# The typed transform of a graph kernel's table stage: halves of 64 rows, queries in two halves, blocks written out

## The chip, the cores and the metric

The kernel runs on one core of one Trainium2 chip. Its engines are TensorE (PE for matmuls, PEld for weight loads), VectorE (DVE), ScalarE (ACT), GpSimd (POOL) and SyncE (SP), which issues most DMAs. The metric is the device time of one execution in microseconds (us); lower is better. The kernel before takes 4958.95 us, the median of three runs (4952.76 to 4963.79).

## The reference

Two layers of a graph transformer over 6250 nodes (128 features, 8 heads of 16) and 206250 edges, sorted by target, with 3 node types and 6 edge types; then a residual and a layer norm. One layer, cut to what matters here:

```python
k = typed_linear(x, ntype, Wk)      # a 128x128 matrix for each node type
q = typed_linear(x, ntype, Wq)
v = typed_linear(x, ntype, Wv)
for t in range(ET):                 # 6 edge types, one 16x16 matrix for each head and type
    kw += where(etype == t, einsum('ehd,hdo->eho', k[src], Watt[:, t]), 0)
    mv += where(etype == t, einsum('ehd,hdo->eho', v[src], Wmsg[:, t]), 0)
a = sum(kw * q[dst], -1) * pri.T[etype] / sqrt(16)     # then a softmax over each target's edges
h = segment_sum(mv * attn, dst)
```

The kernel does not transform each edge. It makes a table that holds, for each node and each of the 6 edge types, the transformed key and the transformed value, and each edge then fetches one row of it. Since the matrix of a type is a separate 16x16 for each head, the 128x128 matrix of one type, `bd`, is block-diagonal: no product couples features 0 to 63 (heads 0 to 3) with features 64 to 127 (heads 4 to 7).

## The kernel before, in words

Each layer has three stages, one after the other: `tables` (the stage that the change touches), `edges` and `node_out`. A stage ends when all engines have finished it. `prepare` runs once, ahead of the first layer.

`tables` works on 25 blocks of 256 nodes (NBLK, NB), with the features on the 128 partitions. Each engine has its own program, in order; semaphores tie them.

- DVE `mask` (L421) makes three copies of a block's node features, in each of which the nodes of the other types are zero. There is one buffer, so the masks of block b+1 wait until the projections of block b are done (L439).
- PE projects (L463, L467): keys and values of the whole block, 3 matmuls each that add up over the types, into one bank; then the queries, 6 matmuls, into another. All 128 rows of the array are used.
- ACT copies keys and values out of the bank into `kv_t` (L493), then the queries (L497).
- PE transforms (L477): for each half block i of 128 nodes, for keys and for values (kv), for types 0 to 2 and 3 to 5 (hf), one matmul on 128 rows with 384 columns into one of four banks. That is 8 matmuls to a block. A bank is written again only after its copy of the half block before is done (L474, L476).
- ACT copies the key banks (L503) and DVE the value banks (L430) into `rows`, 3 types by 128 features at a time.
- SP writes the queries (L401) and then, for each half block, 768 KB of the table (L404). The buffers `rows[:, i]` are used again when the table's transfer has landed.

In the trace each of these fp32 matmuls is two records, each with its weight load ahead of it: 12 records for keys and values, 12 for queries, 16 for the transform of a block. The first of a matmul's two loads carries the wait on a semaphore, its second record the count for others.

The first block is written out; blocks 1 to 24 are a loop on each engine (DVE: 1 to 23, and the last written out).

The stage `edges` also holds matmuls on few rows: L762 spreads 8 rows over 128, between the 128-row matmuls of L740. Nothing there is changed.

Of the kernel before, what the change touches and what calls it, by code (L numbers as in the profile page):

```python
# [28 lines left out]
P = 128  # L29
# [18 lines left out]
NB = 256  # L48
# [314 lines left out]
def tables(nc, l, s, banks, x_t, acc, ntype_b, Wk, Wq, Wv, pri, Watt, Wmsg, table, queries):  # L363

    HALF = ET // 2 * D
    with ExitStack() as ctx:
        def sb(name, shape, dt=F32):
            return ctx.enter_context(nc.sbuf_tensor(f"tab_{name}_{l}", shape, dt))
# [13 lines left out]

        def load_transform(eng, i, a):
            eng.wait_ge(s["bd_zero"], l + 1)
# [4 lines left out]
        with nc.Block() as block:  # L389
            @block.sync  # L390
            def _(sp):
                for w, a in ((wk, Wk), (wv, Wv), (wq, Wq)):
                    sp.dma_start(w[:, :, :], a[l].rearrange("t k n -> k t n")).then_inc(s["w_in"], 16)
                with nc.allow_non_contiguous_dma(reason="48 values"):
                    sp.dma_start(prior[:, :], pri[l].rearrange("h (a t) -> h a t", a=1).to_broadcast([H, HD, ET])).then_inc(s["w_in"], 16)
                load_transform(sp, 0, Watt)
                with sp.Fori(0, NBLK) as b:
                    for i in range(2):
                        if i == 0:
                            sp.wait_ge(s["q_sb"], (blocks(b) + 1))  # L400
                            sp.dma_start(queries[bass.ds(b * NB, NB), :].rearrange("(i p) f -> p i f", p=P), q_rows[:, :, :]).then_inc(s["query_out"], 16)  # L401
                        sp.wait_ge(s["evac_act"], blocks(b) * 4 + 2 * (i + 1))
                        sp.wait_ge(s["evac_dve"], blocks(b) * 4 + 2 * (i + 1))
                        sp.dma_start(table[bass.ds(b * (NB * ET) + i * (P * ET), P * ET), :].rearrange("(p t) f -> p (t f)", t=ET),  # L404
                                     rows[:, i, :, :, :].rearrange("p t k f -> p (t k f)")).then_inc(s["table_out"][i], 16)
                sp.wait_ge(s["query_out"], (l + 1) * NBLK * 16)
                for i in range(2):
                    sp.wait_ge(s["table_out"][i], (l + 1) * NBLK * 16)

            @block.gpsimd  # L410
            def _(pool):
                pool.memset(bd[:, :, :, :], 0.0).then_inc(s["bd_zero"], 1)
                pool.memset(acc[:, :], 0.0).then_inc(s["acc_zero"], 1)

            @block.vector
            def _(dve):
                v = nc.vector

                def mask(b):
                    for t in range(NT):  # L420
                        v.scalar_tensor_tensor(masked[:, t, :], ntype_b[:, bass.ds(b * NB, NB)], float(t), x_t[:, bass.ds(b * NB, NB)],  # L421
                                               ALU.is_equal, ALU.mult).then_inc(s["masked"], 1)

                def evac(b):
                    for i in range(2):
                        for hf in range(2):
                            dve.wait_ge(s["tables_mm"], blocks(b) * 8 + (i * 4 + 2 + hf + 1))
                            if hf == 0:
                                yield i
                            v.tensor_copy(rows[:, i, 3 * hf:3 * hf + 3, 1, :], tab_ps[2 + hf][:, 0:HALF].rearrange("p (t f) -> p t f", f=D)).then_inc(s["evac_dve"], 1)  # L430
# [6 lines left out]
                def block_of(b, more, reuse):  # L437
                    if more:
                        dve.wait_ge(s["kvq_done"], (blocks(b) + 1))  # L439
                        mask(b + 1)  # L440
                    for i in evac(b):
                        if reuse:
                            dve.wait_ge(s["table_out"][i], (blocks(b) * 16))

                block_of(0, True, l > 0)
                with dve.Fori(1, NBLK - 1) as b:
                    block_of(b, True, True)
                block_of(NBLK - 1, False, True)

            @block.tensor  # L450
            def _(pe):
                t_ = nc.tensor
                pe.wait_ge(s["w_in"], 16 * loads * (l + 1))
                pe.wait_ge(s["bd_scaled"], l + 1)

                def block_of(b, reuse):
                    pe.wait_ge(s["masked"], (blocks(b) + 1) * NT)
                    if reuse:
                        pe.wait_ge(s["q_sb"], blocks(b))
                        pe.wait_ge(s["kv_sb"], blocks(b))  # L460
                    for i, w in enumerate((wk, wv)):
                        for t in range(NT):
                            last = t_.matmul(kv_ps[:, i * NB:(i + 1) * NB], w[:, t, :], masked[:, t, :], start=(t == 0), stop=(t == NT - 1))  # L463
                    last.then_inc(s["tables_kv"], 1)
                    for i in range(2):
                        for t in range(NT):
                            last = t_.matmul(q_ps[:, i * D:(i + 1) * D], masked[:, t, i * P:(i + 1) * P], wq[:, t, :], start=(t == 0), stop=(t == NT - 1))  # L467
                    last.then_inc(s["kvq_done"], 1)
                    pe.wait_ge(s["kv_sb"], (blocks(b) + 1))
                    for i in range(2):  # L470
                        for kv in range(2):
                            for hf in range(2):
                                if i == 1:
                                    pe.wait_ge(s["evac_dve" if kv else "evac_act"], blocks(b) * 4 + (hf + 1))  # L474
                                elif reuse:
                                    pe.wait_ge(s["evac_dve" if kv else "evac_act"], blocks(b) * 4 - 2 + (hf + 1))  # L476
                                t_.matmul(tab_ps[2 * kv + hf][:, 0:HALF], kv_t[:, kv, i * P:(i + 1) * P],  # L477
                                          bd[:, kv, 3 * hf:3 * hf + 3, :].rearrange("p t f -> p (t f)"), start=True, stop=True).then_inc(s["tables_mm"], 1)

                block_of(0, l > 0)  # L480
                with pe.Fori(1, NBLK) as b:
                    block_of(b, True)

            @block.scalar
            def _(act):
                a = nc.scalar
                load_transform(act, 1, Wmsg)

                def block_of(b, reuse):
                    act.wait_ge(s["tables_kv"], (blocks(b) + 1))  # L490
                    if reuse:
                        act.wait_ge(s["tables_mm"], blocks(b) * 8)
                    a.activation(kv_t[:, :, :], kv_ps[:, :].rearrange("p (k n) -> p k n", k=2), ACT.Copy).then_inc(s["kv_sb"], 1)  # L493
                    act.wait_ge(s["kvq_done"], (blocks(b) + 1))
                    if reuse:
                        act.wait_ge(s["query_out"], (blocks(b) * 16))
                    a.activation(q_rows[:, :, :], q_ps[:, 0:2 * D].rearrange("p (i f) -> p i f", i=2), ACT.Copy).then_inc(s["q_sb"], 1)  # L497
                    for i in range(2):
                        for hf in range(2):
                            act.wait_ge(s["tables_mm"], blocks(b) * 8 + (i * 4 + hf + 1))  # L500
                            if hf == 0 and reuse:
                                act.wait_ge(s["table_out"][i], (blocks(b) * 16))
                            a.activation(rows[:, i, 3 * hf:3 * hf + 3, 0, :], tab_ps[hf][:, 0:HALF].rearrange("p (t f) -> p t f", f=D), ACT.Copy).then_inc(s["evac_act"], 1)  # L503

                block_of(0, l > 0)
                with act.Fori(1, NBLK) as b:
                    block_of(b, True)


def edge_semaphores(sem):  # L510
# [689 lines left out]
```

## Time and profile before

| what | value |
|---|---|
| median of three runs | 4958.95 us (4952.76 to 4963.79) |
| the profiled execution, first to last instruction (span) | 4957.6 us |
| PE busy, share of the span | 4010.1 us, 81% |
| PEld, DVE | 3555.9 us, 3522.8 us |
| ACT, POOL | 3203.9 us, 3174.5 us |
| matmul records of the typed transform (L477) | 800, of 486 ns each |
| granted TensorE clock, mean over the span | 0.906 of full speed |

The span is what the profiled execution shows of its own time; it lies 1.35 us below the median of the timed runs. Shares of busy time are means over stages with different limits, so the table stage has to be read by itself, from its own stretches. A matmul record's duration is longer than its step to the next one, since matmuls are pipelined: the step is what a stream of them costs.

### The profile page before, as it was taken

To read this page: it belongs to the slowest core of one execution; us is meant where nothing else is said; L and a number is where in the kernel's file an instruction comes from. 1 tells how busy PE (TensorE), PEld (TensorE's weight loads), DVE (VectorE), ACT (ScalarE), POOL (GpSimd) and SP (SyncE) were. 2 spreads that over 40 slices of the span, in tenths; PEclk is the share of its full clock that TensorE was granted. 3 is DMA by queue.
4 is the path that set the end of the run, shared out by engine and by line. 5 is a ranking of instruction groups with operands and counts; after the bars stand their busy time and mean duration, and the time that the engine had idled before them with its cause. 6 is when DMAs were issued, how large, how long until landed. Compare 5 with 4: busy or idle time off the path is not lost. (4 is left out here: it accounts for less than half of the span.)

```text
span 4957.6 us, 127351 instructions
## 1 busy us (share of the span) xinstructions
PE 4010.1 (81%) x27570; PEld 3555.9 (72%) x27570; DVE 3522.8 (71%) x12411; ACT 3203.9 (65%) x7488; POOL 3174.5 (64%) x3460
## 2 busy tenths in 40 slices
PE   4978888888788788888899787888888888788876
PEld 3767777777777777777667677777777777777765
DVE  2327777777777777778733577777777777777777
ACT  2337777777777777777323577777777777777761
POOL 1037777777777777777100777777777777777750
PEclk7988999999999998999899889999989999999988
DMA  5456666666666666666134666666666666666641
GB/s 163 185 199 186 195 192 192 192 190 190 191 191 190 192 193 189 192 194 192 24 152 185 202 186 194 195 193 193 194 193 191 192 191 191 193 192 192 194 126 52
DMA packets 743148, 896.36 MB, mean 181 GB/s; under 512 B 125402, under 2 KB 597070, under 8 KB 742222
## 3 DMA queue, kind: packets, MB, share of 16 engines
q0 software_dynamic: 155136, 423.83, 30.5%
q1 hardware_dynamic: 585422, 464.57, 30.2%
q14 instruction: 637, 5.22, 0.3%
q8 instruction: 161, 2.64, 0.2%
q10 hardware_dynamic: 1792, 0.10, 0.0%
HBM read 795.86 MB, written 92.18 MB: 179 GB/s over the span
## 5 line engine op out<-in xcount | busy, mean ns | idle before, releaser
L631 POOL DMA_INDIRECT edge_kv<-kv_table,edge_ix x3232 | 3111.0, 963 | 963.8 <-issue 902.4
L753 PE MATMUL bank<-edge_onehot,edge_msg 128*128 128x128 f32 x6464 | 985.0, 308 | 104.9 <-DVE edge_msg L829 104.0
L838 DVE TENSOR_TENSOR acc<-acc,bank 128x128 f32 x3232 | 920.5, 285 | 187.1 <-PE bank L758 52.5
L651 ACT ACTIVATE edge_dist<-ramp,edge_ix 128x128 bf16<-128x128 f32 x3232 | 1021.8, 390 | 0.0
L753 PEld LDWEIGHTS bank<-edge_onehot,edge_msg 128*128 128x128 f32 x6464 | 885.9, 216 | 133.7 <-issue 93.2
L724 PE MATMUL bank<-edge_spread,edge_qw 128*128 128x128 f32 x6464 | 932.3, 290 | 32.0 <-DMA edge_qw<-queries 21.0
L740 PE MATMUL bank<-edge_prod,head_sum 128*128 128x128 f32 x6464 | 914.9, 293 | 0.3
L724 PEld LDWEIGHTS bank<-edge_spread,edge_qw 128*128 128x128 f32 x6464 | 843.3, 204 | 52.0 <-ACT edge_spread L665 23.1
L740 PEld LDWEIGHTS bank<-edge_prod,head_sum 128*128 128x128 f32 x6464 | 819.9, 202 | 18.3 <-DVE edge_prod L822 0.7
L732 PE MATMUL bank<-ident,edge_kv 128*128 128x128 f32 x3232 | 528.5, 289 | 276.2 <-DMA edge_kv<-kv_table,edge_ix 274.6
L829 DVE TENSOR_TENSOR edge_msg<-edge_kv,edge_wts_e 128x512 f32<-128x512 f32 x808 | 506.8, 689 | 233.2 <-ACT edge_wts_e L703 232.9
L661 ACT ACTIVATE edge_dist_s<-edge_pl,lane 128x512 bf16<-128x512 bf16 x808 | 572.9, 709 | 126.8 <-issue 108.6
L671 ACT ACTIVATE edge_qe<-bank 128x512 f32<-128x512 f32 x808 | 475.8, 589 | 246.4 <-PE bank L724 239.0
L822 DVE TENSOR_TENSOR edge_prod<-bank,edge_qe 128x512 f32<-128x512 f32 x808 | 553.1, 685 | 107.8 <-PE bank L732 77.0
L732 PEld LDWEIGHTS bank<-ident,edge_kv 128*128 128x128 f32 x3232 | 391.6, 148 | 319.8 <-DMA edge_kv<-kv_table,edge_ix 318.4
L665 ACT ACTIVATE edge_spread<-edge_dist_s 128x512 f32<-128x512 bf16 x808 | 509.1, 630 | 59.5 <-issue 34.5
L654 ACT ACTIVATE edge_onehot<-edge_dist 128x512 f32<-128x512 bf16 x808 | 509.3, 630 | 25.6
L616 POOL COPY edge_ix<-edge_ix 128x16 int32 (+1 forms) x202 | 42.9, 212 | 472.3 <-POOLq L389 471.6
L703 ACT ACTIVATE edge_wts_e<-bank 128x128 f32<-128x128 f32 x202 | 56.1, 278 | 437.6 <-PE bank L800 434.3
L758 PE MATMUL bank<-edge_ends,head_sel 128*8 128x32 f32 x808 | 94.3, 201 | 297.5 <-DVE edge_ends L879 230.8
L758 PEld LDWEIGHTS bank<-edge_ends,head_sel 128*8 128x8 f32 x808 | 39.4, 88 | 362.1 <-DVE edge_ends L879 259.5
L477 PE MATMUL bank<-tab_bd,tab_kv_t 128*128 128x384 f32 x800 | 266.3, 486 | 0.0
(136 smaller groups left out, 3762.5 us busy)
## 6 DMA issues: line engine op xcount, KB each, us to landing
edge_qw<-queries SPq DMA_DIRECT2D x3232, 64.0 KB
edge_pl<-places SPq DMA_DIRECT2D x202, 512.0 KB
kv_table<-tab_rows SPq DMA_DIRECT2D x100, 768.0 KB, 3.3
edge_kv<-kv_table,edge_ix POOLq DMA_INDIRECT x3232
edge_em<-edge_masks SPq DMA_DIRECT2D x202, 192.5 KB
queries<-tab_q_rows SPq DMA_DIRECT2D x50, 128.0 KB, 1.8
edge_tm<-tile_masks SPq DMA_DIRECT2D x202, 4.0 KB
ntype_i<-in_node_type SPq DMA_DIRECT2D x1, 3125.0 KB, 11.6
```

The source lines that it names most:

```text
L631: pool.indirect_dma_start(kv[ch.tri][:, j, :], None, table[:, :], bass.IndirectOffsetOnAxis(ap=ix[ch.tri][:, j:j + 1], axis=0)).then_inc(s ...
L651: last = a.activation(dist[q % 2][:, k, :], ramp[:, :], ACT.Abs, bias=rel[:, j:j + 1], scale=-1.0)
L654: a.activation(onehot[ch.par][:, q * QT:(q + 1) * QT, :], dist[q % 2][:, :, :], ACT.Relu, bias=1.0, scale=-1.0).then_inc(s["onehot"], 1)
L661: a.activation(dist_s[q % 2][:, :], pl[ch.par][:, q * QT * TE:(q + 1) * QT * TE], ACT.Abs, bias=lane[:, 0:1]).then_inc(s["spread_dist"], 1)
L665: a.activation(spread[q % 2][:, :, :].rearrange("p k e -> p (k e)"), dist_s[q % 2][:, :], ACT.Relu, bias=1.0, scale=-1.0).then_inc(s["spre ...
L724: last = t_.matmul(qe_ps[q % 2][:, k * TE:(k + 1) * TE], qw[ch.par][:, q * QT + k, :], spread[q % 2][:, k, :], start=True, stop=True)
L732: last = t_.transpose(kt_ps[q % 2][:, k * TE:(k + 1) * TE], kv[ch.tri][:, q * QT + k, 0:D], ident[:, :])
L740: last = t_.matmul(scores_t(ch), head_sum[:, P - H - H * j:2 * P - H - H * j], prod[q % 2][:, k * TE:(k + 1) * TE], start=(j == 0), stop=( ...
L753: last = t_.matmul(ag_ps[q % 2][:, k * TE:(k + 1) * TE], msg[:, q * QT + k, :], onehot[ch.par][:, q * QT + k, :], start=True, stop=True)
L822: v.tensor_tensor(prod[q % 2][:, :], kt_ps[q % 2][:, :], qe[q % 2][:, :], ALU.mult).then_inc(s["products"], 1)
L829: v.tensor_tensor(msg[:, q * QT:(q + 1) * QT, :].rearrange("p k (h d) -> p k h d", h=H), kv[ch.tri][:, q * QT:(q + 1) * QT, D:2 * D].rearr ...
L838: v.tensor_tensor(acc[:, bass.ds(at[j], TE)], acc[:, bass.ds(at[j], TE)], ag_ps[q % 2][:, k * TE:(k + 1) * TE], ALU.add).then_inc(s["added ...
```

## The change

- The transform's two halves hf are no longer types 0 to 2 and 3 to 5 on all 128 rows, but all 6 types on rows 0 to 63 and on rows 64 to 127 (`r`): as `bd` is block-diagonal, 64 rows of weights and 64 features of each type are all that is needed. Each matmul still has 384 columns (6 types by 64) and its own bank; their number is unchanged.
- The copies of ACT and DVE write 6 types by 64 features at a time instead of 3 by 128 (`typed`).
- The queries of a half block are projected ahead of that half block's transform: keys and values, queries 0, transform 0, queries 1, transform 1.
- The masks have two buffers; DVE makes the masks of block b+2 after the copies of block b.
- SP writes the table's first half ahead of the queries; ACT copies the queries between the copies of the two half blocks.
- All 25 blocks are written out on PE, DVE and ACT instead of a loop; SP keeps its loop.

```diff
-        masked = sb("masked", [P, NT, NB])
+        masked = [sb(f"masked{i}", [P, NT, NB]) for i in range(2)]
+        HP = P // 2
+        def typed(hf, i):
+            return rows[:, i, :, :, hf * HP:(hf + 1) * HP]
...
                     for i in range(2):
-                        if i == 0:
-                            sp.wait_ge(s["q_sb"], (blocks(b) + 1))
-                            sp.dma_start(queries[...], q_rows[:, :, :]).then_inc(s["query_out"], 16)
                         sp.wait_ge(s["evac_act"], blocks(b) * 4 + 2 * (i + 1))
                         sp.wait_ge(s["evac_dve"], blocks(b) * 4 + 2 * (i + 1))
                         sp.dma_start(table[...], rows[:, i, :, :, :]...).then_inc(s["table_out"][i], 16)
+                        if i == 0:
+                            sp.wait_ge(s["q_sb"], (blocks(b) + 1))
+                            sp.dma_start(queries[...], q_rows[:, :, :]).then_inc(s["query_out"], 16)
...
+                    if b >= 2:
+                        dve.wait_ge(s["kvq_done"], blocks(b) - 1)
...
-                            v.tensor_copy(rows[:, i, 3 * hf:3 * hf + 3, 1, :], tab_ps[2 + hf][:, 0:HALF]...)
+                        v.tensor_copy(typed(hf, i)[:, :, 1, :], tab_ps[2 + hf][:, 0:HALF]...)
...
-                block_of(0, True, l > 0)
-                with dve.Fori(1, NBLK - 1) as b:
-                    block_of(b, True, True)
-                block_of(NBLK - 1, False, True)
+                mask(1)
+                for b in range(NBLK):
+                    evac(b, 0)
+                    evac(b, 1)
+                    if b + 2 < NBLK:
+                        mask(b + 2)
...
+                def query(b, i):
+                    if i == 0 and blocks(b) > 0:
+                        pe.wait_ge(s["q_sb"], blocks(b))
+                    for t in range(NT):
+                        last = t_.matmul(q_ps[:, i * D:(i + 1) * D], masked[b % 2][:, t, i * P:(i + 1) * P], wq[:, t, :], ...)
+                    if i == 1:
+                        last.then_inc(s["kvq_done"], 1)
+                def transform(b, i):
+                    if i == 0:
+                        pe.wait_ge(s["kv_sb"], blocks(b) + 1)
+                    for kv in range(2):
+                        for hf in range(2):
+                            r = slice(hf * HP, (hf + 1) * HP)
+                            done = blocks(b) * 4 + (hf + 1) - 2 * (1 - i)
+                            wait(pe, s["evac_dve" if kv else "evac_act"], done)
-                                t_.matmul(tab_ps[2 * kv + hf][:, 0:HALF], kv_t[:, kv, i * P:(i + 1) * P],
-                                          bd[:, kv, 3 * hf:3 * hf + 3, :]..., start=True, stop=True).then_inc(s["tables_mm"], 1)
+                            t_.matmul(tab_ps[2 * kv + hf][:, 0:HALF], kv_t[r, kv, i * P:(i + 1) * P], bd[r, kv, :, r],
+                                      start=True, stop=True).then_inc(s["tables_mm"], 1)
-                with pe.Fori(1, NBLK) as b:
-                    block_of(b, True)
+                for b in range(NBLK):
+                    project(b)
+                    query(b, 0)
+                    transform(b, 0)
+                    query(b, 1)
+                    transform(b, 1)
...
+                for b in range(NBLK):
+                    act.wait_ge(s["tables_kv"], blocks(b) + 1)
+                    wait(act, s["tables_mm"], blocks(b) * 8)
+                    a.activation(kv_t[:, :, :], ...).then_inc(s["kv_sb"], 1)
+                    evac(b, 0)
+                    act.wait_ge(s["kvq_done"], blocks(b) + 1)
+                    wait(act, s["query_out"], blocks(b) * 16)
+                    a.activation(q_rows[:, :, :], ...).then_inc(s["q_sb"], 1)
+                    evac(b, 1)
```

## Rows read from the trace of the kernel before

**Rows 1.** The page: span and instructions, then busy us (share) xinstructions of each engine.
```profile
span 4957.6 us, 127351 instructions
...
PE 4010.1 (81%) x27570; PEld 3555.9 (72%) x27570; DVE 3522.8 (71%) x12411; ACT 3203.9 (65%) x7488; POOL 3174.5 (64%) x3460
```

**Rows 2.** Layers 0 and 1: stretch, length; busy PE PEld DVE ACT POOL; clock, DMA share, GB/s.
```profile
90.00:296.00 206.00, 206.00 (x908) 151.06 (x908) 75.02 (x158) 66.12 (x135) 0.00 (x0) 1.00 0.48 189
...
2500.00:2730.00 230.00, 228.06 (x998) 166.63 (x997) 81.96 (x172) 73.65 (x150) 0.00 (x0) 0.99 0.47 182
```

**Rows 3.** The same view: one block, then its keys and values, its queries, its transform.
```profile
156.35:165.44 9.09, 9.09 (x41) 6.66 (x40) 3.32 (x8) 2.95 (x6) 0.00 (x0) 1.00 0.48 187
...
156.35:158.94 2.59, 2.59 (x13) 2.28 (x12) 0.68 (x2) 0.00 (x0) 0.00 (x0) 1.00 0.76 306
158.94:160.28 1.34, 1.34 (x13) 1.33 (x12) 0.00 (x0) 0.60 (x1) 0.00 (x0) 1.00 0.83 330
160.28:165.44 5.16, 5.16 (x18) 3.05 (x17) 2.65 (x6) 2.35 (x5) 0.00 (x0) 1.00 0.25 91
```

**Rows 4.** Timeline of that block: start us, us, engine line op names xcount [idle before].
```profile
158.94 1.50 PE L467 MATMUL bank<-tab_wq,tab_masked 128*128 128x128 f32 x12
159.23 0.60 ACT L493 ACTIVATE tab_kv_t<-bank 128x512 f32<-128x512 f32 x1 [3.47 <-PE bank L463]
...
160.28 5.33 PE L477 MATMUL bank<-tab_bd,tab_kv_t 128*128 128x384 f32 x16
...
161.13 0.49 ACT L503 ACTIVATE tab_rows<-bank 128x384 f32<-128x384 f32 x1
...
162.51 1.11 DVE L430 COPY tab_rows<-bank 128x384 f32<-128x384 f32 x2 [0.80 <-PE bank L477]
```

**Rows 5.** Groups by line, layer 0, 92 to 310 us: count, busy us, mean ns.
```profile
L477 PE MATMUL bank<-tab_bd,tab_kv_t 128*128 128x384 f32 x385 | 128.3, 486 | 0.0
...
L430 DVE COPY tab_rows<-bank 128x384 f32<-128x384 f32 x96 | 53.4, 558 | 59.0 <-PE bank L477 56.8
L503 ACT ACTIVATE tab_rows<-bank 128x384 f32<-128x384 f32 x97 | 47.6, 491 | 44.5 <-PE bank L477 42.0
```

**Rows 6.** Timelines of PE and PEld in stage edges, around two records on 8 rows.
```profile
1180.66 0.28 PE L740 MATMUL bank<-edge_prod,head_sum 128*128 128x128 f32 x1
...
1180.87 0.40 PE L762 MATMUL bank<-edge_sides,head_rep 8*128 8x32 f32 x2
...
1180.87 0.29 PEld L762 LDWEIGHTS bank<-edge_sides,head_rep 8*128 8x128 f32 x2
...
1181.00 0.27 PE L762 MATMUL bank<-edge_sides,head_rep 8*128 8x32 f32 x1
1181.20 1.05 PE L740 MATMUL bank<-edge_prod,head_sum 128*128 128x128 f32 x7
```

**Rows 7.** Timeline of PE, first matmuls of the first three blocks of layer 0.
```profile
81.43 2.90 PE L463 MATMUL bank<-tab_masked,tab_wk 128*128 128x256 f32 x6 [44.86 <-DVE tab_bd L434]
...
92.72 1.46 PE L463 MATMUL bank<-tab_masked,tab_wk 128*128 128x256 f32 x6
...
101.81 1.46 PE L463 MATMUL bank<-tab_masked,tab_wk 128*128 128x256 f32 x6
```

**Rows 8.** DMA issues: count, KB each, median us from issue to landing.
```profile
kv_table<-tab_rows SPq DMA_DIRECT2D x100, 768.0 KB, 3.3
```

**Rows 9.** Timeline of the stage's end in layer 0 and the start of stage edges.
```profile
305.72 5.33 PE L477 MATMUL bank<-tab_bd,tab_kv_t 128*128 128x384 f32 x16
...
310.44 1.20 DVE L430 COPY tab_rows<-bank 128x384 f32<-128x384 f32 x2 [1.38 <-PE bank L477]
315.63 0.35 SPq L595 DMA_DIRECT2D edge_pl<-places  x1
```

More of the change, by code:

```diff
@@ L398, in _ @@
                     for i in range(2):
-                        if i == 0:
-                            sp.wait_ge(s["q_sb"], (blocks(b) + 1))
-                            sp.dma_start(queries[bass.ds(b * NB, NB), :].rearrange("(i p) f -> p i f", p=P), q_rows[:, :, :]).then_inc(s["query_out"], 16)
                         sp.wait_ge(s["evac_act"], blocks(b) * 4 + 2 * (i + 1))
@@ L405, in _ @@
                                      rows[:, i, :, :, :].rearrange("p t k f -> p (t k f)")).then_inc(s["table_out"][i], 16)
+                        if i == 0:
+                            sp.wait_ge(s["q_sb"], (blocks(b) + 1))
+                            sp.dma_start(queries[bass.ds(b * NB, NB), :].rearrange("(i p) f -> p i f", p=P), q_rows[:, :, :]).then_inc(s["query_out"], 16)
                 sp.wait_ge(s["query_out"], (l + 1) * NBLK * 16)
@@ L419, in mask, with evac @@
                 def mask(b):
+                    if b >= 2:
+                        dve.wait_ge(s["kvq_done"], blocks(b) - 1)
                     for t in range(NT):
-                        v.scalar_tensor_tensor(masked[:, t, :], ntype_b[:, bass.ds(b * NB, NB)], float(t), x_t[:, bass.ds(b * NB, NB)],
+                        v.scalar_tensor_tensor(masked[b % 2][:, t, :], ntype_b[:, b * NB:(b + 1) * NB], float(t), x_t[:, b * NB:(b + 1) * NB],
                                                ALU.is_equal, ALU.mult).then_inc(s["masked"], 1)
[L424 to L430, printed above, removed]
+                def evac(b, i):
+                    for hf in range(2):
+                        dve.wait_ge(s["tables_mm"], blocks(b) * 8 + (i * 4 + 2 + hf + 1))
+                        if hf == 0 and blocks(b) > 0:
+                            dve.wait_ge(s["table_out"][i], blocks(b) * 16)
+                        v.tensor_copy(typed(hf, i)[:, :, 1, :], tab_ps[2 + hf][:, 0:HALF].rearrange("p (t f) -> p t f", f=HP)).then_inc(s["evac_dve"], 1)
                 mask(0)
@@ L435, in _ @@
                                        ALU.mult, ALU.mult).then_inc(s["bd_scaled"], 1)
[L437 to L443, printed above, removed]
-                block_of(0, True, l > 0)
-                with dve.Fori(1, NBLK - 1) as b:
-                    block_of(b, True, True)
-                block_of(NBLK - 1, False, True)
+                mask(1)
[4 more added lines that the diff above has]
+                        mask(b + 2)
             @block.tensor
@@ L454, in _, with project @@
                 pe.wait_ge(s["bd_scaled"], l + 1)
-                def block_of(b, reuse):
+                def project(b):
                     pe.wait_ge(s["masked"], (blocks(b) + 1) * NT)
-                    if reuse:
-                        pe.wait_ge(s["q_sb"], blocks(b))
+                    if blocks(b) > 0:
                         pe.wait_ge(s["kv_sb"], blocks(b))
@@ L462, in block_of @@
                         for t in range(NT):
-                            last = t_.matmul(kv_ps[:, i * NB:(i + 1) * NB], w[:, t, :], masked[:, t, :], start=(t == 0), stop=(t == NT - 1))
+                            last = t_.matmul(kv_ps[:, i * NB:(i + 1) * NB], w[:, t, :], masked[b % 2][:, t, :], start=(t == 0), stop=(t == NT - 1))
                     last.then_inc(s["tables_kv"], 1)
-                    for i in range(2):
-                        for t in range(NT):
-                            last = t_.matmul(q_ps[:, i * D:(i + 1) * D], masked[:, t, i * P:(i + 1) * P], wq[:, t, :], start=(t == 0), stop=(t == NT - 1))
@@ L468, in block_of @@
[L468 to L476, printed above, removed]
-                                t_.matmul(tab_ps[2 * kv + hf][:, 0:HALF], kv_t[:, kv, i * P:(i + 1) * P],
-                                          bd[:, kv, 3 * hf:3 * hf + 3, :].rearrange("p t f -> p (t f)"), start=True, stop=True).then_inc(s["tables_mm"], 1)
@@ L480, in _ @@
-                block_of(0, l > 0)
-                with pe.Fori(1, NBLK) as b:
-                    block_of(b, True)
+                def query(b, i):
+                    if i == 0 and blocks(b) > 0:
+                        pe.wait_ge(s["q_sb"], blocks(b))
+                    for t in range(NT):
+                        last = t_.matmul(q_ps[:, i * D:(i + 1) * D], masked[b % 2][:, t, i * P:(i + 1) * P], wq[:, t, :], start=(t == 0), stop=(t == NT - 1))
+                    if i == 1:
+                        last.then_inc(s["kvq_done"], 1)
@@ new lines, in transform @@
+                def transform(b, i):
+                    if i == 0:
+                        pe.wait_ge(s["kv_sb"], blocks(b) + 1)
+                    for kv in range(2):
+                        for hf in range(2):
+                            r = slice(hf * HP, (hf + 1) * HP)
[3 more added lines that the diff above has]
+                                      start=True, stop=True).then_inc(s["tables_mm"], 1)
@@ L487, in _, with evac @@
                 load_transform(act, 1, Wmsg)
[L489 to L492, printed above, removed]
+                def evac(b, i):
+                    for hf in range(2):
+                        act.wait_ge(s["tables_mm"], blocks(b) * 8 + (i * 4 + hf + 1))
+                        if hf == 0 and blocks(b) > 0:
+                            act.wait_ge(s["table_out"][i], blocks(b) * 16)
+                        a.activation(typed(hf, i)[:, :, 0, :], tab_ps[hf][:, 0:HALF].rearrange("p (t f) -> p t f", f=HP), ACT.Copy).then_inc(s["evac_act"], 1)
+                for b in range(NBLK):
+                    act.wait_ge(s["tables_kv"], blocks(b) + 1)
+                    wait(act, s["tables_mm"], blocks(b) * 8)
                     a.activation(kv_t[:, :, :], kv_ps[:, :].rearrange("p (k n) -> p k n", k=2), ACT.Copy).then_inc(s["kv_sb"], 1)
-                    act.wait_ge(s["kvq_done"], (blocks(b) + 1))
-                    if reuse:
-                        act.wait_ge(s["query_out"], (blocks(b) * 16))
+                    evac(b, 0)
+                    act.wait_ge(s["kvq_done"], blocks(b) + 1)
+                    wait(act, s["query_out"], blocks(b) * 16)
                     a.activation(q_rows[:, :, :], q_ps[:, 0:2 * D].rearrange("p (i f) -> p i f", i=2), ACT.Copy).then_inc(s["q_sb"], 1)
[L498 to L507, printed above, removed]
+                    evac(b, 1)
 def edge_semaphores(sem):
```

## The prediction

> **What bounds the kernel now.** First the page: PE is busy 81% of the span, but DVE, ACT and POOL are at 64 to 71% too [rows 1], so the share doesn't say what a change in one stage is worth. The change touches only the table stage, so second the busy time by stretch: over 206.00 us of the stage in layer 0 PE is busy 206.00, at the full granted clock, while DVE is busy 75.02 and ACT 66.12; in layer 1 it is 228.06 of 230.00 [rows 2]. Third the same view for one block: 9.09 us, all of them PE's: 2.59 for keys and values, 1.34 for queries, 5.16 for the typed transform; DVE needs 3.32, ACT 2.95, and DMA is busy for 0.48 of it, 4.4 us [rows 3]. The reader is to see that PE streams without a gap and that no other engine needs half of a block's time. Fourth the stage's ends: block starts lie 11.29 us apart once and then 9.09 [rows 7], and stage edges begins at 315.63, some 4 us after DVE's last copy [rows 9]. The stages follow each other, so what PE saves or loses in one block moves the end 50 times (25 blocks, 2 layers).
>
> **The change, part by part.**
>
> *The transform.* Its 16 records take 15 steps and a last record, 5.33 us with 0.486 for the last [rows 4, 5], so a step is 0.323; 16 of them are the 5.16. After the change there are still 16 records of 384 columns; each matmul only uses 64 rows. No row here shows two matmuls on different rows side by side. The bounds: if they don't overlap, a half block still takes 8 steps, 2.58; if the two of a pair run wholly together, 4 steps, 1.29. Between them lies what the order of the program makes likely: a matmul is two records on the same rows and into the same bank, so its second record can't begin before the first has streamed, and records start in the order of the program in all timelines I read. Then for matmuls A, B (keys) and C, D (values) of a half block, with A and C on the lower rows: A1 at 0; A2 and B1 at 0.323; B2 and C1 at 0.646; C2 and D1; D2; the end after 5 steps, 1.61. I take this: 1.61 twice is 3.23 instead of 5.16, 1.94 less per block.
>
> *Going between 128 rows and 64.* Queries between the transforms make four such passages per block. The nearest row is the 8-row matmul among 128-row ones: its first record starts 0.21 after the record before (1180.66, 1180.87), where a 128-column record's step is 1.34/12 = 0.112; back, 0.20 (1181.00, 1181.20), and the seven records after it take 1.05, six steps in 0.77, so the first of them is 0.21 long [rows 3, 6]. By starts alone, there and back costs 0.75 where four steps are 0.45: 0.30. The first load on either side lies bare, and the 8-row records stream shorter (32 columns, a quarter of 0.112), so with 0.10 of pause and 0.10 of bare load each way it is 0.40. Lower bound nothing, if 64 rows are not treated as 8 are; I take 0.40 as the price of a kind seen, two round trips, 0.80 per block.
>
> *Half of the queries ahead of the first transform.* Before, 12 query records lie between keys and values and the transform, and cover ACT's copy `kv_t`: it starts 0.29 after the first of them and ends at 159.83; PE goes on at 160.28 [rows 4]. Now 6 records (0.67) end at 159.61, plus the 0.10 pause 159.71. ACT starts 0.04 after a matmul's modelled end (160.28+0.323+0.486 = 161.09 to 161.13 [rows 4, 5]); with as much back to PE, the transform can begin at 159.87. A new wait, 0.16 per block; none if ACT starts sooner without the loop's registers, 0.45 if PE's sequencer adds another 0.3. Behind it in PE's order stands everything, so it counts in full.
>
> *Copies, queries, masks, SP.* The copies move the same 384 columns (0.558 and 0.491 [rows 5]); with 64 in a run instead of 128 I take the same, and their cover is large: DVE 3.32 and ACT 2.95 of some 8 us, so even 50% more would hide. Bank reuse: the second half block's first matmul starts 1.61 + 0.2 + 0.67 + 0.2 = 2.68 after the first's. A completes at 0.323 + 0.52 = 0.85, ACT copies A and B by 1.9; C and D complete by 1.81, DVE is done by 2.7, and D needs that only at 2.68 + 0.97. No stall, about 0.9 in hand. The query copy on ACT now stands between two pairs of copies where it is idle. The masks come two blocks ahead, off the path. SP's table write ahead of the queries frees `rows[:, 0]`: from A's completion 2 us of copies, then 3.3 of transfer [rows 8], 5.3 in a block of 8: fits. DMA's 4.4 us per block fits as well.
>
> *Blocks written out.* PE has no idle time before its matmuls in the loop [rows 5], so dropping its branches gives nothing. Fresh code costs nothing that shows: the second block, the loop's first turn, takes the same 9.09 as later ones; the first's 11.29 is a stream begun after 44.86 idle [rows 7], which stays, with its masks of block 1 now behind PE's start.
>
> *Ends.* C and D complete nearer together, so DVE's second copy ends some 0.3 later behind PE, 0.6 for two layers.
>
> *Sum.* 2.59 + 1.34 + 3.23 + 0.80 + 0.16 = 8.12 per block, 0.97 less, times 50 is 48.5; less 0.6, 48. The span 4957.6 becomes 4909.6, with the 1.35 to the median of the runs **4911 us**. Its own range, at no price or 0.45 for waits and none or the full price of passages: 4863 to 4926.
>
> **A rule weighed.** The trace shows the second 8-row record's load beginning with the first record still ahead (1180.87 to 1181.00, two loads in 0.29 [rows 6]), so loads are covered on few rows too. The Trainium skill, TensorE: Matmul & The Clock Gate, section The mechanism, says that a weight load overlaps a matmul in flight only when their row groups differ; the row speaks against that as a general rule. By it, every second record of a matmul would wait for its own load, which is the third rival below. The Trainium skill's section Measured speedup vs the span model, on the same page (a pack takes one matmul's time and about 4 ns for each further one), would give the first rival; no trace here shows such a pack.
>
> **The rivals.**
>
> 1. *Pairs run wholly side by side.* Each pair of rows keeps its own order, a half block takes 1.29: 2.59 + 1.34 + 2.58 + 0.96 = 7.47, 81 less: 4878 us. For it: rows and banks of a pair are disjoint. Against: starts in program order. With free passages as well, 4838.
> 2. *Each load starts only when the record before it has.* Then B1 comes a load (0.11) after A2: A1 0, A2 0.32, B1 0.43, B2 0.76, C1 0.87, end 1.94: 8.77 per block, 16 less, 4943. For it: in the timelines a load starts as the record before it does [rows 6].
> 3. *A second record waits for its own load,* 0.11 bare for each matmul but pairs overlapping otherwise: a half block ends at 2.35, 9.59 per block, 25 more: 4984, slower.
> 4. *No overlap: the pairs take turns.* The place is L477's new matmul, the price the passages and the new wait with nothing against them: 5.16 + 3.93 + 0.96 = 10.05, 48 more: 5007. It decides as soon as a half block takes over 2.10. For it: no row of this trace shows any two matmuls overlapping. That the change then doesn't do what it says is this case. With bare loads too (16 of 0.11), 5095.
>
> **How the numbers follow.** Forecast 0.42, rival 1 0.18, rival 2 0.13, rival 3 0.09, rival 4 0.15, with bare loads 0.03. The range 4858 to 4986 takes in the forecast, rivals 1 to 3 and half of the cheap end, and leaves out some 2 in 10 above and below. A measurement of this kernel can tell about 0.2% (10 us) from no change. Rival 2 splits: 0.08 of it faster, 0.05 the same. Faster is 0.42 + 0.18 + 0.08, less 0.01 for passages dearer than the full price; same 0.06; slower 0.09 + 0.15 + 0.03 = 0.27.
>
> **What would show it.** The step between records of the new matmuls: two starts together every 0.32 (forecast), four records in two steps (rival 1), starts 0.32 and 0.11 apart in turn (2), or 0.32 alone (4). The step from the last query to the first 64-row record, about 0.2 where nothing is waited for; PE idle ahead of the first transform, ended by ACT's `kv_t`, about 0.16. Block starts 8.1 apart. PE should stay the engine that ends the block, with copies waiting for it. The forecast is wrong if starts lie 0.32 apart throughout, if ACT or DVE ends PE's waits at the bank reuse, or if the clock falls below 1.00 in the stage.

## The result, and the profile after

The changed kernel takes 4876.4 us (median of four runs, 4871.96 to 4882.72) against 4961.4 us for the kernel before on the same chip: a ratio of 0.9833, 95% interval 0.9819 to 0.9847, so 85 us or 1.7% faster. The forecast was 4911; the time lies inside the range and within 2 us of the first rival, 4878.

The profiled execution has a span of 4881.0 us, 76.6 less than before. The two table stages account for more than that: from the first projection to the first gather of stage edges, layer 0 took 235.3 us before (81.43 to 316.77) and 193.6 after (82.20 to 275.82), layer 1 234.8 (2498.80 to 2733.61) and 192.4 (2453.21 to 2645.59), 84.1 together. The other 7.5 us lie in stages that the change doesn't touch, above all in stage edges, which was 4.6 us shorter than before in layer 0 and 12.1 longer in layer 1 of this execution, the slowest of the four. The medians of the timed runs differ by 85. Timelines of layer 0, the first gather of the kernel before, then the first projection and the first gather of the kernel after:

```profile
316.77 1.12 POOL L631 DMA_INDIRECT edge_kv<-kv_table,edge_ix  x1 [0.93 <-POOL edge_ix L616]
...
82.20 2.90 PE L463 MATMUL bank<-tab_masked,tab_wk 128*128 128x256 f32 x6 [45.41 <-DVE tab_bd L441]
...
275.82 1.12 POOL L639 DMA_INDIRECT edge_kv<-kv_table,edge_ix  x1 [0.93 <-POOL edge_ix L624]
```

Busy time by stretch, kernel after, as in [rows 2, 3]: first the stage in either layer, then one block, and the block's parts: keys and values, queries 0, transform 0, queries 1, transform 1. Columns: stretch, length, busy of PE, PEld, DVE, ACT, POOL, clock, DMA share, GB/s.

```profile
90.00:260.00 170.00, 169.55 (x921) 118.35 (x921) 70.11 (x162) 62.71 (x139) 0.00 (x0) 1.00 0.60 231
2462.00:2640.00 178.00, 177.09 (x962) 123.49 (x960) 72.57 (x166) 65.85 (x146) 0.00 (x0) 1.00 0.60 232
...
203.02:210.41 7.39, 7.37 (x42) 5.14 (x40) 3.05 (x7) 2.72 (x7) 0.00 (x0) 1.00 0.60 231
203.02:205.72 2.70, 2.70 (x15) 2.39 (x14) 2.02 (x5) 0.33 (x1) 0.00 (x0) 1.00 1.00 380
205.72:206.56 0.84, 0.83 (x7) 0.64 (x5) 0.00 (x0) 0.60 (x1) 0.00 (x0) 1.00 1.03 419
206.56:208.05 1.49, 1.48 (x8) 0.69 (x8) 0.00 (x0) 0.54 (x2) 0.00 (x0) 1.00 0.39 153
208.05:208.92 0.87, 0.87 (x8) 0.74 (x6) 0.76 (x2) 0.33 (x1) 0.00 (x0) 1.00 0.02 7
208.92:210.41 1.49, 1.49 (x9) 0.69 (x8) 0.26 (x1) 0.93 (x3) 0.00 (x0) 1.00 0.16 66
```

PE still ends the block, at a granted clock of 1.00, with DVE and ACT at some 40%. A block takes 7.39 us instead of 9.09 [rows 3]: 1.70 less, 50 times, is the 85 us. The two transforms, each with its bare first load (a weight load beside which no matmul runs) and the pause behind it, are 1.49 each, where one transform of the whole block was 5.16.

Timeline of that block, kernel after, as in [rows 4]:

```profile
205.72 0.83 PE L471 MATMUL bank<-tab_wq,tab_masked 128*128 128x128 f32 x6
205.92 0.60 ACT L510 ACTIVATE tab_kv_t<-bank 128x512 f32<-128x512 f32 x1 [2.57 <-PE bank L463]
206.56 0.95 PEld L484 LDWEIGHTS bank<-tab_bd,tab_kv_t 64*128 64x128 f32 x8 [0.21 <-ACT tab_kv_t L510]
206.57 1.56 PE L484 MATMUL bank<-tab_bd,tab_kv_t 64*128 64x384 f32 x8
207.51 0.87 ACT L505 ACTIVATE tab_rows<-bank 128x384 f32<-128x384 f32 x2 [1.00 <-PE bank L484]
208.06 0.74 PEld L471 LDWEIGHTS bank<-tab_wq,tab_masked 128*128 128x128 f32 x6 [0.55 <-issue]
208.06 0.94 PE L471 MATMUL bank<-tab_wq,tab_masked 128*128 128x128 f32 x6
208.16 1.02 DVE L437 COPY tab_rows<-bank 128x384 f32<-128x384 f32 x2 [3.01 <-PE bank L484]
208.92 1.56 PE L484 MATMUL bank<-tab_bd,tab_kv_t 64*128 64x384 f32 x8
```

Eight records of 384 columns now take 1.56 us, where sixteen took 5.33 and eight steps were 2.58. PE reaches the queries 1.49 after the transform's first record, and that includes a bare first load and the pause ahead of the queries. A narrow window at the transform's start shows the pair itself:

```profile
206.27 0.28 PE L471 MATMUL bank<-tab_wq,tab_masked 128*128 128x128 f32 x1
206.57 0.59 PE L484 MATMUL bank<-tab_bd,tab_kv_t 64*128 64x384 f32 x2
```

Two records begin and end within 0.59, and one alone lasts up to 0.587 (482 to 587 ns in this trace). In the trace's single records (one for each load and matmul, in ns) the two starts lie 6 to 7 ns apart, the next two follow 0.43 later (0.10 more than a step, as the first loads are bare), and from there two start together every 0.322. The four records of a pair thus run in two steps, as the first rival had it.

### The profile page after: what moved, and what is told of

Same layout as the page of the kernel before. It is cut to its first block and busy times, and to the rows that moved or that the text cites. A ratio compares the mean times of both kernels' runs of the same rounds, so it can differ in the third digit from the quotient of the medians.

```text
span 4881.0 us, 126377 instructions
## 1 busy us (share of the span) xinstructions
PE 3900.0 (80%) x27570; PEld 3451.2 (71%) x27570; DVE 3509.4 (72%) x12411; ACT 3194.0 (65%) x7488; POOL 3172.2 (65%) x3460
## 5 line engine op out<-in xcount | busy, mean ns | idle before, releaser
L732 PE MATMUL bank<-edge_spread,edge_qw 128*128 128x128 f32 x6464 | 919.3, 288 | 25.0 <-DMA edge_qw<-queries 22.2
L732 PEld LDWEIGHTS bank<-edge_spread,edge_qw 128*128 128x128 f32 x6464 | 831.1, 201 | 44.7 <-ACT edge_spread L673 24.0
L437 DVE COPY tab_rows<-bank 128x384 f32<-128x384 f32 x200 | 102.3, 553 | 225.7 <-PE bank L484 225.7
```

Of the source, the lines that this page charges most:

```text
L732: last = t_.matmul(qe_ps[q % 2][:, k * TE:(k + 1) * TE], qw[ch.par][:, q * QT + k, :], spread[q % 2][:, k, :], start=True, stop=True)
```

## The experiments

The theory: the split by rows carries the gain, since each half of the rows keeps its own order of work; passages between 128 and 64 rows cost about 0.2 us each; the order of the queries hides copies. Besides the times, the block time, read from the starts of the first projections behind the first blocks, is steady to a few ns in each profile (but for three blocks of g32 and g32_six, told there), so it separates what the timed runs can't.

| kernel | us per block | median us | ratio to before, 95% interval |
|---|---|---|---|
| before | 9.090 | 4961.4 / 4959.0 / 4957.9 (three sets of runs) | 1 |
| after | 7.391 | 4876.4 | 0.9833 (0.9819 to 0.9847) |
| rows128 | 9.374 | 4974.8 | 1.0032 (1.0020 to 1.0043) |
| by_rows | 7.404 | 4876.2 | 0.9832 (0.9816 to 0.9849) |
| q_first | 7.632 | 4889.2 | 0.9854 (0.9837 to 0.9870) |
| looped | 7.550 | 4886.6 | 0.9853 (0.9836 to 0.9869) |
| act_looped | 7.473 | 4874.8 (one run) | none |
| q_first_six | 6.906 | 4852.6 | 0.9783 (0.9767 to 0.9799) |
| g32 | 6.499 | 4831.6 | 0.9744 (0.9728 to 0.9760) |
| g32_six | 6.261 | 4821.5 | 0.9721 (0.9704 to 0.9737) |

### The split by rows alone undone (rows128)

```diff
-            return rows[:, i, :, :, hf * HP:(hf + 1) * HP]
+            return rows[:, i, 3 * hf:3 * hf + 3, :, :]
...
-                            t_.matmul(tab_ps[2 * kv + hf][:, 0:HALF], kv_t[r, kv, i * P:(i + 1) * P], bd[r, kv, :, r],
+                            t_.matmul(tab_ps[2 * kv + hf][:, 0:HALF], kv_t[:, kv, i * P:(i + 1) * P], bd[:, kv, 3 * hf:3 * hf + 3, :].rearrange("p t f -> p (t f)"),
```

> The changed kernel with only the split by rows undone: halves of the transform are types 0 to 2 and 3 to 5 on all 128 rows again; queries in halves, two mask buffers and written-out blocks stay. If the split carries the whole gain, a block costs 2.59 + 1.34 + 5.16 and no passage between 128 and 64 rows, but the first transform waits about 0.29 us for the copy of keys and values, which half of the queries no longer covers: 9.38 us per block, 0.29 more than before, so 14 us slower than the kernel before (about 4975 us). If the new order or the written-out blocks carry part of the gain, it is faster than the kernel before; at half of the gain, some 4920 us.

Measured: 4974.8 us, 16 slower than the kernel before, and 9.374 us per block. All the rest of the change, without the split, loses. Timeline of PE and ACT, this kernel:

```profile
208.28 0.83 PE L471 MATMUL bank<-tab_wq,tab_masked 128*128 128x128 f32 x6
208.48 0.60 ACT L510 ACTIVATE tab_kv_t<-bank 128x512 f32<-128x512 f32 x1 [3.39 <-PE bank L463]
...
209.13 0.94 PEld L484 LDWEIGHTS bank<-tab_bd,tab_kv_t 128*128 128x128 f32 x4 [0.21 <-ACT tab_kv_t L510]
```

Half of the queries ends 0.67 after 208.28, at 208.95, and the transform's first load waits for the copy until 209.13; these 0.18 and the 0.11 of that load, now bare, make the 0.29 that was expected. Given the rest of the change, the split is worth 9.374 - 7.391 = 1.98 us per block, 99 us.

### The same matmuls in the order of the rows (by_rows)

```diff
-                    for kv in range(2):
-                        for hf in range(2):
+                    for hf in range(2):
+                        for kv in range(2):
...
-                                      start=True, stop=True).then_inc(s["tables_mm"], 1)
+                                      start=True, stop=True).then_inc(s["half_mm"][hf], 1)
```

DVE and ACT wait on the count of the half they copy.

> The changed kernel with the four matmuls of a half block in another order: keys and values on the lower rows, then keys and values on the upper rows, each half of the rows with its own count. Theory (each half of the rows keeps its own queue, so that two matmuls overlap wherever they stand in the program): same time as the changed kernel, 4877 us within 8. Rival (only neighbours in the program start together; what stands behind a matmul on busy rows waits): the upper rows begin no earlier than the second record of the second matmul, 0.97 us late for each half block, 1.9 us per block, 97 us slower than the changed kernel (4974 us).

Measured: the changed kernel's time (4876.2), 7.404 us per block. Timeline of PE, this kernel:

```profile
205.20 1.57 PE L485 MATMUL bank<-tab_bd,tab_kv_t 64*128 64x384 f32 x8
206.69 0.94 PE L472 MATMUL bank<-tab_wq,tab_masked 128*128 128x128 f32 x6
```

The eight records again take 1.57, though the program now gives four records on the lower rows before the first on the upper ones. In the single records those on the upper rows start 13 to 14 ns behind those on the lower, and the counts of the two halves rise in turn (205.62 and 205.64, then 206.27 and 206.28), which the program's order doesn't. So a matmul on free rows passes the ones that wait for busy rows, three records at least, and adjacency in the program isn't needed. The rival is out by 97 us. It also means that a common count over both halves may rise in another order than the program's; the changed kernel keeps its common count because its order alternates the halves.

### Both query halves ahead of the transforms (q_first)

```diff
                     query(b, 0)
+                    query(b, 1)
                     transform(b, 0)
-                    query(b, 1)
                     transform(b, 1)
```

> The changed kernel with both halves of the queries ahead of the first transform. Theory (the query half between the transforms hides the copies of the banks): two passages go (0.4 us per block) and the 0.09 us wait for the copy of keys and values, but the second transform now waits for its banks: its value matmul on the upper rows can start only when DVE's second copy ends, 2.6 us after the first transform begins, so both transforms together take 3.36 instead of 2.69 us; net 0.2 us more per block, about 9 us slower than the changed kernel (4886 us). Rival (copies are never late, passages are what counts): 0.49 us less per block, 24 us faster (4852 us).

Measured: 4889.2 us and 7.632 us per block, 0.24 more than the changed kernel where 0.2 was expected. Timeline, this kernel:

```profile
202.28 3.58 PE L484 MATMUL bank<-tab_bd,tab_kv_t 64*128 64x384 f32 x16
203.23 0.87 ACT L505 ACTIVATE tab_rows<-bank 128x384 f32<-128x384 f32 x2 [1.58 <-PE bank L484]
203.77 1.01 PEld L484 LDWEIGHTS bank<-tab_bd,tab_kv_t 64*128 64x128 f32 x6 [0.54 <-ACT tab_rows L505]
203.88 1.02 DVE L437 COPY tab_rows<-bank 128x384 f32<-128x384 f32 x2 [4.05 <-PE bank L484]
...
204.95 0.29 PEld L484 LDWEIGHTS bank<-tab_bd,tab_kv_t 64*128 64x128 f32 x2 [0.17 <-DVE tab_rows L437]
```

The last loads start only at 204.95, when DVE's second copy is done (203.88 + 1.02 = 204.90). The intervals of the two times overlap; the block time is what tells them apart.

### The same order with six banks (q_first_six)

```diff
-        kv_ps, q_ps, tab_ps = banks[0], banks[1], banks[2:6]
+        kv_ps, q_ps, tab_ps = banks[0], banks[1], banks[2:8]
...
+            return tab_ps[2 * ((blocks(b) * 4 + i * 2 + kv) % 3) + hf]
...
-                            wait(pe, s["evac_dve" if kv else "evac_act"], done)
...
+                            was = blocks(b) * 4 + i * 2 + kv - 3
+                            if was >= 0:
+                                pe.wait_ge(s["evac_dve" if was % 2 else "evac_act"], was // 2 * 2 + hf + 1)
```

> Both query halves ahead of the first transform, as in the earlier run, but the four pairs of a block go round three pairs of banks (six banks instead of four). Theory (that order lost by its late copies alone and gained by two passages fewer and the covered copy of keys and values): the second transform finds its banks free, the block is 7.39 - 0.40 - 0.09 = 6.90 us, 24 us faster than the changed kernel (4852 us). Rival (passages between 128 and 64 rows cost less than 0.2 us each, or something else made the second transform late): 7.2 to 7.6 us per block, no gain over the changed kernel.

Measured: 4852.6 us, 6.906 us per block, where 6.90 was expected. Sixteen records in one go, with no wait between, timeline of this kernel:

```profile
203.53 1.50 PE L475 MATMUL bank<-tab_wq,tab_masked 128*128 128x128 f32 x12
203.73 0.60 ACT L515 ACTIVATE tab_kv_t<-bank 128x512 f32<-128x512 f32 x1 [2.57 <-PE bank L467]
204.96 2.24 PEld L489 LDWEIGHTS bank<-tab_bd,tab_kv_t 64*128 64x128 f32 x16
204.96 2.85 PE L489 MATMUL bank<-tab_bd,tab_kv_t 64*128 64x384 f32 x16
```

Two passages and the wait for the copy of keys and values, gone, give 7.391 - 6.906 = 0.485 us, so the prices of 0.2 and 0.09 that were read from the changed kernel's own rows add up.

### The blocks in loops again (looped, act_looped)

```diff
-                for b in range(NBLK):
-                    project(b)
...
+                block_of(0, 0)
+                block_of(1, 1)
+                with pe.Fori(1, NBLK // 2) as h:
+                    block_of(h * 2, 0)
+                    block_of(h * 2 + 1, 1)
+                block_of(NBLK - 1, 0)
```

DVE is changed alike, and ACT has a loop of one block to a turn.

> The changed kernel with its blocks in a loop of two blocks again (the first two and the last ones written out) on PE, DVE and ACT, all else the same. Theory (written-out blocks give nothing, the loop's branches lie beside a busy PE): same time as the changed kernel, 4876 us within 5. Rival (the passages leave PE's sequencer no lead, so a loop's branch and registers are bare): 0.2 to 0.4 us for each turn of two blocks, 5 to 10 us slower.

Measured: 4886.6 us; its interval overlaps that of the changed kernel, but a block of the loop takes 7.550 instead of 7.391 us, 0.16 more or 7 to 8 us in all. The theory, no difference, falls. Timeline, looped kernel:

```profile
201.18 0.83 PE L479 MATMUL bank<-tab_wq,tab_masked 128*128 128x128 f32 x6
201.46 0.60 ACT L524 ACTIVATE tab_kv_t<-bank 128x512 f32<-128x512 f32 x1 [2.65 <-PE bank L471]
202.18 0.95 PEld L492 LDWEIGHTS bank<-tab_bd,tab_kv_t 64*128 64x128 f32 x8 [0.36 <-issue]
202.19 1.56 PE L492 MATMUL bank<-tab_bd,tab_kv_t 64*128 64x384 f32 x8 [0.18 <-ACT tab_kv_t L524]
```

ACT's copy begins 0.28 after the first query record, 0.20 in the changed kernel (205.72 to 205.92); PE's first load comes 0.12 after the copy's end (202.06 to 202.18) instead of 0.05 (206.51 to 206.56). Both blocks of PE's turn show it, so it isn't the branch. The single records show the waits themselves. Two waits stand ahead of the copy, and two ahead of the load; the value of the second depends on the block. Written out, the copy itself carries the wait for the projections and starts 0.02 after their count rises (205.894 to 205.917), and the load 0.04 after the copy's count rises (206.523 to 206.565). In the loop that first wait is carried by a register instruction of the second wait's line (at 201.374 on ACT, at 202.092 on PE), and the copy and the load follow it only 0.083 and 0.086 later (201.457, 202.178). To part the two, only ACT was put back into its loop:

> The changed kernel with only ScalarE's blocks in a loop again; PE and DVE stay written out. Theory (a wait against a value that the engine first works out in a register comes later, and of ACT's waits only the one ahead of its copy of keys and values ends on the path): the block grows from 7.39 to 7.47 us, half of what the kernel with all three loops showed (7.55), the other half being PE's own registers. Rival (ACT's loop is hidden and PE's registers carry all of it): 7.39 us.

Measured: 7.473 us per block (7.473 to 7.479). ACT's wait is half of it, 0.08; the other 0.08 is left for PE's, which has no run of its own but shows the register instruction ahead of its load. (The single time, 4874.8, can't tell 4 us.)

### Four groups of 32 rows (g32, g32_six)

The same argument goes one step on: the matrix is block-diagonal in groups of 32 features too.

```diff
+                        for g in range(4):
+                            r = slice(g * GP, (g + 1) * GP)
+                            if kv == 0:
+                                wait(pe, s["evac_act" if g < 2 else "evac_dve"], blocks(b) * 4 + (g % 2 + 1) - 2 * (1 - i))
+                            t_.matmul(tab_ps[g][:, kv * ET * GP:(kv + 1) * ET * GP], kv_t[r, kv, i * P:(i + 1) * P], bd[r, kv, :, r],
+                                      start=True, stop=True).then_inc(s["group_mm"][g], 1)
```

GP is 32. Each bank holds a group's keys and values, and each group has its own count.

> The changed kernel with the transform in four groups of 32 rows (two heads each): for each half block four matmuls of 192 columns for keys and four for values, one bank for each group that holds both; ACT copies two of the banks, DVE two. Theory (each group of rows keeps its own queue and its loads run beside those of the others): a transform streams for 0.65 instead of 1.29 us; the second one then waits for DVE's second copy, some 0.3 us; the block is 7.39 - 1.29 + 0.30 = 6.40 us, 50 us faster than the changed kernel (4827 us). Rival A (only two groups of rows run at once): 7.4 us per block, the time of the changed kernel. Rival B (weight loads take turns, 0.107 us each, and four of them must fit into a step of 0.16 us): a transform takes 1.7 us, the block 8.2 us, 41 us slower than the changed kernel.

Measured: 4831.6 us, 6.499 us per block (6.40 expected). Timeline, this kernel:

```profile
204.19 0.64 PEld L489 LDWEIGHTS bank<-tab_bd,tab_kv_t 32*128 32x128 f32 x16 [0.21 <-ACT tab_kv_t L516]
204.19 0.93 PE L489 MATMUL bank<-tab_bd,tab_kv_t 32*128 32x192 f32 x16
...
205.23 1.02 DVE L442 COPY tab_rows<-bank 128x384 f32<-128x384 f32 x2 [2.64 <-PE bank L489]
205.92 1.30 PE L489 MATMUL bank<-tab_bd,tab_kv_t 32*128 32x192 f32 x16
```

Sixteen records in 0.93 us: four groups run at once, and their loads with them, since sixteen loads in turn, at the 0.11 of 128-column loads on all rows [rows 3], would alone take 1.8. Both rivals are out. The second transform takes 1.30 instead of 0.93: it waits for DVE's second copy, 0.37 where 0.30 was worked out. With the banks going round six:

```diff
-        kv_ps, q_ps, tab_ps = banks[0], banks[1], banks[2:6]
+        kv_ps, q_ps, tab_ps = banks[0], banks[1], banks[2:8]
...
+            return tab_ps[((blocks(b) * 2 + i) * 4 + g) % 6]
```

> The same four groups of 32 rows, going round six banks, so that the second transform of a block finds two banks free and waits only for ACT's two copies. Theory (what is left in the way is the copies): 0.13 instead of 0.30 us of wait, the block is 6.23 us, 58 us faster than the changed kernel (4818 us). Rival (DVE's copies were not what the second transform waited for): the time of the kernel with four groups and four banks.

Measured: 4821.5 us, 6.261 us per block (6.23 expected), 55 us faster than the changed kernel and the best of all. What queues up next shows in its list of waits from 120 to 240 us (who waited for whom, us in total, times, longest):

```profile
DVE tab_rows L446 <- DMA kv_table<-tab_rows: 5.1, 4, 1.4
ACT tab_rows L516 <- DMA kv_table<-tab_rows: 4.4, 4, 1.3
...
PEld bank L495 <- ACT tab_kv_t L522: 4.0, 19, 0.2
```

In 4 of some 20 blocks the copies wait for the table's transfer, and here it doesn't reach PE: these blocks stay at 6.26. In layer 1 it does, once in this profile; timeline of ACT and PE there:

```profile
2502.03 0.87 ACT L516 ACTIVATE tab_rows<-bank 128x384 f32<-128x384 f32 x2 [1.25 <-DMA kv_table<-tab_rows]
...
2502.56 1.31 PE L495 MATMUL bank<-tab_bd,tab_kv_t 32*128 32x192 f32 x16
```

The second transform then takes 1.31 instead of 1.06, and the block 6.51 us. In g32 two blocks of layer 1 are longer in the same way, 6.64 and 6.66. A still shorter block would probably meet the table's transfers more often, which no run shows.

## Why the prediction was right or wrong

- *What bounds the stage* was right: PE ends the block before and after, and 50 times a block's saving (85 us) is within 1 us both of what the two table stages became shorter by (84.1) and of the change of the time (85.0).
- *The transform* is the step that failed. It was taken as staggered, 5 steps or 1.61 us per half block, on the ground that records start in the order of the program in all timelines read. Those timelines hold only records on all rows or on the same 8 rows; they couldn't show what two disjoint halves do. Measured is the lower bound of that step, 4 steps or 1.29 per half block: the four pairs of starts lie 0.426, 0.323 and 0.322 apart, three steps with one bare load, and the last pair streams for a fourth. For two half blocks that is 2.58. The term was too dear by 0.65 us per block, 32 us of the 35 between forecast and result. The first rival, 7.47 per block, had it; the second and third, both built on the order of loads and records, and the fourth, no overlap, are out by the trace and by by_rows. The Trainium skill, TensorE: Matmul & The Clock Gate, section Measured speedup vs the span model, gives a pack one matmul's time and about 4 ns more per further one. The pairs of this trace come close to it, with starts 6 to 7 ns apart.
- *Passages* were right in kind and size: 0.80 predicted. What a block takes beyond streaming is 7.39 - 2.59 - 1.34 - 2.58 = 0.88, of which 0.09 is the new wait and 0.79 the four passages. Each has a pause of 0.09 and a bare load of 0.10: the load shows in the 2.70 instead of 2.59 for keys and values, load and pause in the 0.87 instead of 0.67 for the second six query records, and pause and new wait in the 0.84 of the first six. That q_first_six gained 0.485 by two passages and the wait fewer bears the prices out. The 8-row rows of stage edges [rows 6] were a fair stand-in. The Trainium skill, TensorEngine Tiling (Array Packing), section Key Properties, says that a change of tiling mode drains TensorE. In this trace the pause and the bare first load behind it are 0.2 us together; that the pause is a drain is not shown.
- *The wait for the copy of keys and values* was there, with 0.09 instead of 0.16: from the last query record to the first record on 64 rows it is 0.30 (206.27 to 206.57), against 0.20 at the passage ahead of the second transform. ACT came sooner than in the loop, 0.20 behind the first query record instead of 0.29; PE followed the copy's end by 0.05, about the 0.04 that was worked out.
- *Blocks written out* were costed at nothing, and that term was missed: 0.16 us per block, some 8 us. The argument held for the kernel before, where 12 query records hid those waits; the change itself took that cover away, and the text priced it only as "none if ACT starts sooner".
- *Copies, masks, SP, ends*: no wait for banks at the second transform, as worked out, but with less in hand: DVE's second copy ends at 209.18 and its bank's next load starts at 209.36, 0.18 later where 0.9 was worked out for the longer transform. q_first shows what stands there without the query half. The second mask buffer and SP's order have no run of their own; in the stage PE's list of waits holds only that for the copy of keys and values (5.0 us in 24 blocks) and the pauses at the passages. At the stage's end DVE's last copy ends 0.45 further behind PE, where 0.3 was forecast. Copies of 64-feature runs take 488 and 553 ns, as before [rows 5].

The sum of the missed terms: 48 forecast, 32 for the transform, and for the wait 3 to 4, which is 84. ACT's half of the gain of writing out is that shorter wait. PE's half stood in the forecast by luck: the 0.04 that it took for PE behind the copy was read on ACT, and a loop on PE shows 0.12.

That the time lies inside the range doesn't speak for the forecast's transform: the range was drawn to take in the first three rivals. And the first rival's 4878 is nearer than its parts: its block is 0.08 us too dear, which makes 4 us, and the runs of the kernel before in this comparison lie 2.4 us above those that its sum began with.

## What to carry to other kernels

A block-diagonal matrix wastes the array: split the contraction into groups of rows (64, and here 32), give each group its own bank and its own count, and matmuls of the same number of columns run side by side, in both orders that were tried. Price each passage between full and split rows (0.2 us here) and each copy that the shorter matmuls no longer hide; here the order with fewer passages lost with four banks (q_first) and paid with six (q_first_six). A cost of zero that rests on cover must be priced again when the same change removes the cover, as the waits in the loops were.

## What the runs showed of the hardware that was not expected

- Matmuls on disjoint rows pass each other: in by_rows the fifth record of the program starts 13 to 14 ns behind the first, ahead of the second to fourth.
- Weight loads of different row groups overlap: sixteen loads in 0.64 us in g32, each for 128 columns, where the loads of queries on all rows follow each other every 0.11 [rows 3].
- The second record's load on the same rows is hidden too: in steady state two records start every 0.322 us, the step of [rows 4], with nothing added for loads.
- Where a loop works out the value of a second wait in a register, the register instruction carries the first wait, and what stands behind it came 0.08 us later than written out, on ACT (act_looped against the changed kernel: 7.473 and 7.391 us per block).
- Two copies that find their banks ready together overlap: 0.87 us on ACT for two of 0.49, starting 0.39 apart, and 1.02 on DVE for two of 0.55.
